# Third block's feed-forward in one block, with gates for eight tiles at a time

**Trace summary.** One profiled execution on the slowest core, in us unless ns is written; L12 is line 12 of the kernel. 1 busy time (PEld: TensorE's weight loads), 2 busy tenths in 40 slices (PEclk: granted clock), 3 DMA queues, 4 the chain that ended last, 5 costly groups with the idle time before them and its releaser, 6 DMA issues. The chain is left out here.

```text
span 1814.5 us, 28465 instructions
## 1 busy us (share of the span) xinstructions
PE 1480.9 (82%) x8632; PEld 1094.7 (60%) x8632; DVE 1032.7 (57%) x2508; ACT 805.3 (44%) x1905; POOL 485.8 (27%) x717
## 2 busy tenths in 40 slices
PE   4648999789999999556599986865567739999997
PEld 3537888667777777423477764541343527667665
DVE  3766888865555555578666655545666523333332
ACT  3223444465555555456555544325546612332331
POOL 0532222263333433100264420000000442222222
PEclk9668999989999999889799999955888759999999
DMA  7141000019500000000000000013000651111110
GB/s 258 47 128 35 23 23 23 4 36 290 128 1 1 1 1 1 35 0 0 3 1 1 1 1 23 1 50 139 1 0 1 222 197 42 48 48 50 46 47 6
DMA packets 64019, 89.26 MB, mean 49 GB/s; under 512 B 7056, under 2 KB 55072, under 8 KB 62880
## 3 DMA queue, kind: packets, MB, share of 16 engines
q1 hardware_dynamic: 58624, 75.08, 13.5%
q0 software_dynamic: 5280, 12.74, 2.1%
HBM read 56.09 MB, written 33.54 MB: 49 GB/s over the span
## 5 line engine op out<-in xcount | busy, mean ns | idle before, releaser
L1218 POOL TENSOR_SCALAR XT<-XT,l1x_rs 128x256 f32<-128x256 f32 x256 | 117.8, 479 | 191.0 <-DVE l1x_rs L1130 191.0
L1134 DVE TENSOR_REDUCE l1x_nmax<-bank 128x2 f32<-128x512 f32 x128 | 87.4, 684 | 110.5 <-PE bank L982 110.5
L1075 ACT ACTIVATE XT<-bank,l1x_nmax 128x256 f32<-128x256 f32 x256 | 118.7, 471 | 68.5 <-DVE l1x_nmax L1134 68.5
L2227 PE MATMUL bank<-l3x_wu,XT 128*128 x312 | 142.6, 601 | 0.8 <-ACT XT L2261 0.6
L2236 PE MATMUL bank<-l3x_wd,CT 128*128 x624 | 141.4, 380 | 1.7 <-DVE CT L2304 1.6
L994 PE MATMUL bank<-ident,XT 128*128 128x128 f32 x768 | 120.7, 280 | 8.9 <-POOL XT L1218 3.3
L2236 PEld LDWEIGHTS bank<-l3x_wd,CT 128*128 128x128 f32 x624 | 115.9, 191 | 16.5 <-issue 2.6
L789 DVE SCALAR_TENSOR_TENSOR X<-bank,l0f_gates,X 128x256 f32<-128x256 f32 x288 | 118.9, 474 | 0.0
L994 PEld LDWEIGHTS bank<-ident,XT 128*128 128x128 f32 x768 | 84.3, 140 | 42.6 <-POOL XT L1218 23.6
L2271 ACT ACTIVATE CT<-bank,l3x_b 128x128 f32<-128x128 f32 x156 | 44.5, 368 | 139.3 <-PE bank L2245 139.3
L1141 DVE COPY l1x_pt<-bank 128x512 f32<-128x512 f32 x128 | 87.8, 686 | 30.2 <-PE bank L994 30.2
(11 more groups left out here) (517 smaller groups left out, 3892.0 us busy)
## 6 DMA issues: line engine op xcount, KB each, us to landing
slots<-blank SPq DMA_DIRECT2D x9, 1987.5 KB, 22.8
l3x_wu<-in_L_ffn_W SPq DMA_DIRECT2D x8, 1024.0 KB
l3x_wd<-in_L_ffn_W SPq DMA_DIRECT2D x8, 1024.0 KB
XT<-slots SPq DMA_DIRECT2D x39, 132.5 KB, 2.1
qweights<-tern_q SPq DMA_DIRECT2D x3, 1024.0 KB, 3.9
l0e_wu<-in_L_ffn_upT SPq DMA_DIRECT2D x18, 128.0 KB, 2.1
l0e_wd<-in_L_ffn_downT SPq DMA_DIRECT2D x18, 128.0 KB, 2.1
X<-in_x SPq DMA_DIRECT2D x1, 2048.0 KB, 8.2
```

Source lines behind the costliest of these rows:

```text
L1075: act.activation(pr[n % 3][:, i, q, :], sc[(2 * n + i) % 3][:, q * S:(q + 1) * S], ACT.Exp, bias=nmax[:, n % 3, i, q:q + 1], accum_out=sum ...
L1134: dve.tensor_reduce(nmax[:, n % 3, i, :], sc[(2 * n + i) % 3][:].rearrange("p (q s) -> p q s", q=QT), AX, ALU.max, negate=True).then_inc(m ...
L1218: pool.tensor_scalar(t, t, rs[:, n % 3, i, q:q + 1], 1.0, ALU.mult, ALU.mult).then_inc(norm_ok, 1)
L2227: last = pe.matmul(up_b[half][:], xT[:, k, :], wu[:, ds(e * KD + k, 1), half * CH:(half + 1) * CH].rearrange("p a n -> p (a n)"), start=k ...
```

**Old kernel.**

- median of three runs: 1811.87 us (1810.94 to 1814.45)
- the profiled execution, its span: 1816.25 us, 1814.5 us
- mean granted clock of TensorE: 0.901 of full
- busy: TensorE / its weight loads: 1480.9 us (82%) / 1094.7 us (60%)
- busy: VectorE, ScalarE, GpSimd: 1032.7 us (57%), 805.3 us (44%), 485.8 us (27%)
- this stage (norm and feed-forward): from 1094 to 1210 us of the span

**Computes.**

```python
V = einsum('bsh,dh->bsd', layernorm(x), Wv) + bv          # 2048 x 256
Vf = V.reshape(-1, 256)
r = Vf @ Wg.T + bg                                        # 8 experts
pv = einsum('epd,nd->nep', Wp, Vf)
c = sqrt(sum(pv * pv, axis=-1)) / sqrt(8)
s = _ln(r, g_r, b_r) + sigmoid(alpha) * _ln(c, g_c, b_c)
topv, sel = top_k(s, 2)
w = softmax(topv, axis=-1)
for e in range(8):
    h = silu(Vf @ W1[e].T + b1[e])                        # 32 hidden
    out = h @ W2[e].T + b2[e]
    we = sum(where(sel == e, w, 0.0), axis=-1)
    delta = delta + out * we[:, None]
x = x + (Vf + delta)
```

**Change tried.** The norm moves into the block of the products; loads, turning and copying run there as well. The weights' arrival is waited for by each engine where it first uses them. All four chunks of V (`vT`), the first products' results (`r`), gates and hidden activations are kept, and the gates are computed for two halves of eight tiles. PSUM is divided anew: banks 0 and 1 hold V, banks 2 and 3 alternate for the tiles' products, banks 4 to 7 hold turned rows, and later banks 4 and 5 the outputs, banks 0, 6 and 7 the turned gates and hidden activations. TensorE does all first products, then for each chunk half of its outputs, the turning of the next chunk and the other half. Outputs are added to X after the gates of both halves. ScalarE now copies all of the turned hidden activations, into two alternating buffers. Lines that only size a buffer or load as before are left out.

```diff
--- before.py
+++ after.py
@@ -1423,165 +1423,247 @@
     NH = E * INNER
     N1 = E + NH + E * PROJ
     W = E + 8 - TOP
+    HALVES = 2
+    TH, CPH = NT // HALVES, NC // HALVES
     with ExitStack() as ctx:
         def sb(n, shape, dt=F32):
             return ctx.enter_context(nc.sbuf_tensor("l2f_" + n, shape, dt))
         wv, w1, w2 = sb("wv", [P, KD, D]), sb("w1", [P, KD, N1]), sb("w2", [P, KD, D])
         bv, b1, b2 = sb("bv", [P, KD]), sb("b1", [P, N1]), sb("b2", [E, D])
         gb, alpha = sb("gb", [P, 2, 2, E]), sb("alpha", [P, 1])
-        vT, r, pv2 = sb("vT", [P, 2, KD, CH]), sb("r", [P, TPC, N1]), sb("pv2", [P, TPC, E * PROJ])
-        css = sb("css", [P, TPC * E])
-        z, zc, mean, var = sb("z", [P, 2, TPC, E]), sb("zc", [P, 2, TPC, E]), sb("mean", [P, 2 * TPC]), sb("var", [P, 2 * TPC])
-        vals, top, rep = sb("vals", [P, TPC, W]), sb("top", [P, TPC, 8]), sb("rep", [P, TPC, W])
-        mask, ex, sm, we = sb("mask", [P, TPC, E]), sb("ex", [P, TPC, E]), sb("sm", [P, TPC, 1]), sb("we", [P, TPC, E])
-        hid, hT, weT = sb("hid", [P, TPC, NH]), sb("hT", [P, 2, CH]), sb("weT", [E, CH])
+        xn, vT, r = sb("xn", [P, 2, TPC, D]), sb("vT", [P, NC, KD, CH]), sb("r", [P, NT, N1])
+        pv2, css = sb("pv2", [P, TH, E * PROJ]), sb("css", [P, TH * E])
+        z, zc, mean, var = sb("z", [P, 2, TH, E]), sb("zc", [P, 2, TH, E]), sb("mean", [P, 2 * TH]), sb("var", [P, 2 * TH])
+        vals, top, rep = sb("vals", [P, TH, W]), sb("top", [P, TH, 8]), sb("rep", [P, TH, W])
+        mask, ex, sm, we = sb("mask", [P, TH, E]), sb("ex", [P, TH, E]), sb("sm", [P, TH, 1]), sb("we", [P, NT, E])
+        hid, hT, weT = sb("hid", [P, NT, NH]), sb("hT", [P, 2, 2, CH]), sb("weT", [E, 2, CH])
+        norm = Normaliser(K, "l2f_ln", ctx)
...
-        layernorm(K, "l2f_ln", load, have_stats=K.first < 5)
...
+        xn_ready, t_done, t_read = (K.sem("l2f_" + n) for n in ("xn", "tdone", "tread"))
...
+        LOADED = 16 * 8
         with nc.Block() as block:
+            @block.sync
+            def _(sp):
+                n = load_rows(sp, wv, a["L2_ffn_WvT"], loaded) + load_rows(sp, w1, a["L2_ffn_W1cat"], loaded)
...
+                assert n + 16 * len(small) == LOADED
+                sp.wait_ge(loaded, LOADED)
+
             @block.tensor
             def _(pe):
+                def turn_rows(c):
+                    pe.wait_ge(xn_ready, TPC * (c + 1))
+                    if c >= 2:
+                        pe.wait_ge(t_read, KD * (c - 1))
+                    for k in range(KD):
+                        for j in range(TPC):
+                            last = pe.transpose(bank[4 + c % 2 * KD + k][:, j * P:(j + 1) * P], xn[:, c % 2, j, k * P:(k + 1) * P], K.ident[:])
+                        last.then_inc(t_done, 1)
+
                 def first_products(c):
-                    if c >= 2:
-                        pe.wait_ge(added, TPC * (c - 1))
+                    pe.wait_ge(t_read, KD * (c + 1))
+                    if c:
+                        pe.wait_ge(v_ok, KD * c)
                     for m in range(KD):
                         for k in range(KD):
                             last = pe.matmul(bank[m][:], wv[:, k, m * P:(m + 1) * P], XT[:, k, c * CH:(c + 1) * CH], start=k == 0, stop=k == KD - 1)
                         last.then_inc(v_done, 1)
                     pe.wait_ge(v_ok, KD * (c + 1))
+                    for j in range(TPC):
+                        t = c * TPC + j
+                        if t >= 2:
+                            pe.wait_ge(r_ok, t - 1)
+                        for k in range(KD):
+                            last = pe.matmul(bank[2 + t % 2][:, 0:N1], vT[:, c, k, j * P:(j + 1) * P], w1[:, k, :], start=k == 0, stop=k == KD - 1)
+                        last.then_inc(s_done, 1)
+
+                def turn_hidden(c):
+                    pe.wait_ge(h_ok, c // CPH + 1)
+                    pe.wait_ge(v_ok, KD * NC)
+                    pe.wait_ge(t_read, KD * NC)
                     if c:
-                        pe.wait_ge(r_ok, TPC * c)
+                        pe.wait_ge(t_ok, 3 * c)
                     for j in range(TPC):
-                        for k in range(KD):
-                            last = pe.matmul(bank[2 + j][:, 0:N1], vT[:, c % 2, k, j * P:(j + 1) * P], w1[:, k, :], start=k == 0, stop=k == KD - 1)
-                        last.then_inc(s_done, 1)
-                first_products(0)
-                for c in range(NC):
-                    if c + 1 < NC:
-                        first_products(c + 1)
-                    else:
-                        pe.wait_ge(added, TPC * (NC - 1))
-                    pe.wait_ge(h_ok, c + 1)
-                    for j in range(TPC):
-                        pe.transpose(bank[0][0:E, j * P:(j + 1) * P], we[:, j, :], K.ident[:])
+                        pe.transpose(bank[0][0:E, j * P:(j + 1) * P], we[:, c * TPC + j, :], K.ident[:])
                     for k in range(2):
                         for j in range(TPC):
-                            last = pe.transpose(bank[6 + k][:, j * P:(j + 1) * P], hid[:, j, k * P:(k + 1) * P], K.ident[:])
+                            last = pe.transpose(bank[6 + k][:, j * P:(j + 1) * P], hid[:, c * TPC + j, k * P:(k + 1) * P], K.ident[:])
                     last.then_inc(turned, 1)
+
+                def outputs(c, half):
                     pe.wait_ge(t_ok, 3 * (c + 1))
-                    for j in range(TPC):
+                    if c:
+                        pe.wait_ge(added, TPC * (c - 1) + 2 * half + 2)
+                    for j in (2 * half, 2 * half + 1):
                         w = slice(j * P, (j + 1) * P)
-                        y = bank[j // 2][:, (j % 2) * D:(j % 2 + 1) * D]
-                        pe.matmul(y, weT[:, w], b2[:], start=True, stop=False)
+                        y = bank[4 + half][:, (j % 2) * D:(j % 2 + 1) * D]
+                        pe.matmul(y, weT[:, c % 2, w], b2[:], start=True, stop=False)
                         for k in range(2):
-                            pe.matmul(y, hT[:, k, w], w2[:, k, :], start=False, stop=False)
+                            pe.matmul(y, hT[:, c % 2, k, w], w2[:, k, :], start=False, stop=False)
                         for k in range(KD):
 
-                            last = pe.matmul(y[:, k * P:(k + 1) * P], vT[:, c % 2, k, w], K.ident[:], start=False, stop=k == KD - 1)
-                        last.then_inc(y_done, 1)
+                            last = pe.matmul(y[:, k * P:(k + 1) * P], vT[:, c, k, w], K.ident[:], start=False, stop=k == KD - 1)
+                    last.then_inc(y_done, 1)
+                turn_rows(0)
+                turn_rows(1)
+                pe.wait_ge(loaded, LOADED)
+                first_products(0)
+                turn_rows(2)
+                first_products(1)
+                turn_rows(3)
+                first_products(2)
+                first_products(3)
+                turn_hidden(0)
+                for c in range(NC):
+                    outputs(c, 0)
+                    if c + 1 < NC:
+                        turn_hidden(c + 1)
+                    outputs(c, 1)
 
             @block.scalar
             def _(act):
-                act.wait_ge(al, 1)
-                act.activation(alpha[:], alpha[:], ACT.Sigmoid).then_inc(sg, 1)
+                def copy_x(c):
+                    for k in range(KD):
+                        act.wait_ge(t_done, KD * c + k + 1)
+                        act.activation(XT[:, k, c * CH:(c + 1) * CH], bank[4 + c % 2 * KD + k][:], ACT.Copy).then_inc(t_read, 1)
 
                 def copy_v(c):
-                    if c >= 2:
-                        act.wait_ge(y_done, TPC * (c - 1))
                     for m in range(KD):
                         act.wait_ge(v_done, KD * c + m + 1)
-                        act.activation(vT[:, c % 2, m, :], bank[m][:], ACT.Identity, bias=bv[:, m:m + 1]).then_inc(v_ok, 1)
+                        act.activation(vT[:, c, m, :], bank[m][:], ACT.Identity, bias=bv[:, m:m + 1]).then_inc(v_ok, 1)
+
+                def root_css(h):
+                    act.wait_ge(css_ok, h + 1)
+                    act.activation(z[:, 1, :, :].rearrange("p t e -> p (t e)"), css[:], ACT.Sqrt, scale=1.0 / PROJ).then_inc(c_ok, 1)
+
+                def root_var(h):
+                    act.wait_ge(var_ok, h + 1)
+                    act.activation(var[:], var[:], ACT.Sqrt).then_inc(std_ok, 1)
+
+                def exp_silu(h):
+                    act.wait_ge(sh, h + 1)
+                    act.activation(ex[:], ex[:], ACT.Exp).then_inc(xp, 1)
+                    w = slice(h * TH, (h + 1) * TH)
+                    act.activation(hid[:, w, :], r[:, w, E:E + NH], ACT.Silu).then_inc(silu, 1)
+
+                def copy_turned(c):
+                    act.wait_ge(turned, c + 1)
+                    if c >= 2:
+                        act.wait_ge(y_done, 2 * (c - 1))
```

(155 more changed lines are left out.)

**Effect.** Run time went down by 0.74%.

The changed kernel takes 1801.43 us, the median of 11 runs (1790.82 to 1805.48); the kernel before, run beside it, took 1813.12 us (11 runs, 1810.43 to 1820.38). The ratio is 0.9926, with a 95% interval of 0.9906 to 0.9945: faster by 10 to 17 us. It lies inside the range of the prediction, 1787 to 1820 us, and 8 us above its figure.

A forecast was written before the change was run, and what follows sets the result against it. TensorE, 62.73 of 76.00 us busy, and the ring's waits were taken to bound the stage. Gains of 28.0 us less 7.4 us of costs gave 20.6, taken as 19: 1793 us, range 1787 to 1820.

The forecast's parts named there:

- Earlier first products: At the stage's start: without the barrier at 1105.95, TensorE's first products start about 3.8 us earlier.
- what was forecast elsewhere: Between the first products: the turning of chunks 2 and 3 moves there and costs 2.2 us of TensorE.
- Waits of the ring: TensorE's waits for added outputs (3.0 us), turned hidden copies (4.6) and gated activations (7.2) fall out, 14.8 us together.
- 2.6 us of new wait: Ahead of the outputs: TensorE waits about 2.6 us for the first turned hidden copy.
- The half clock of the last chunk: Last turn and outputs, 1186.61 to 1206.6, about 18.8 us busy at half clock; at full clock 9.4 us shorter.
- New wait at the third chunk's products: Third products wait about 1.2 us while VectorE chooses for eight tiles and cannot empty their two banks.
- the banks' term: At the third products: about 1.2 us of waiting for two banks that VectorE cannot empty.
- the sum: Whole stage: 28.0 us of gains less 7.4 us of new costs is 20.6 us, taken as 19.
- the rival: A new wait before the outputs halves the clock for sixteen output tiles: about 34 us lost, 1826 us; slower had chance 0.16.
- 1.4 us wait for banks at the second chunk's outputs: Second chunk's outputs: TensorE waits about 1.4 us for banks that VectorE frees only after the second half's gates.

The follow-up runs named there:

- the first fill: The kernel before with ten extra TensorE products in its wait for the last chunk's gates; 1810.93 us against 1812.78 us, ratio 0.9996.

**Why the prediction was right, and where its terms were off.**

The kernel is faster because TensorE, which bounds this stage, no longer goes round a ring of gates, turns, outputs and additions for each chunk. Between the first product and the end of the outputs it waited 18.4 us before (3.6 for the copy of V, 7.2 for the gated activations, 4.6 for their turned copies, 3.0 for added outputs) and 8.4 us after (5.9 for the copy of V, 2.4 for the turned copies). In the longest of the old waits, 4.9 us ahead of the last chunk's turn, the granted clock fell to half, and the last turn and outputs ran at it; with that wait filled by products whose results nobody reads the clock held and the stage took 8.7 us less. The stage went from 116.0 to 98.2 us in the two traces, the kernel by a ratio of 0.9926 (0.9906 to 0.9945), from 1813.12 to 1801.43 us.

- **Earlier first products, 3.8 us forecast.** Right: they start 8.0 instead of 11.8 us into the stage, 3.7 us less, the barrier replaced by a wait for the last weights, 1.06 us in this trace and 0.16 us in a second execution of the same kernel. It costs what was forecast elsewhere: the turning of two chunks, 2.1 us of TensorE, now lies between the products. With the norm alone put back into its own block the stage took 98.6 us, against 98.2 us: in the change as it is, the merge pays for itself and no more, as its copies in ScalarE's queue also lengthen the wait at the third chunk (3.58 against 2.07 us). Against the kernel with the Sigmoid moved (95.8 us), where that wait is 2.06 us, the separate block costs 2.8 us.
- **Waits of the ring, 14.8 us forecast.** The waits for added outputs, for the turned copies and for the gated activations are 3.0, 4.6 and 7.2 us before and 0, 2.4 and 0 after. The 2.4 us are the wait ahead of the first outputs, forecast as 2.6 us of new wait. Right in all three parts.
- **The half clock of the last chunk, 9.4 us forecast.** Right in kind and nearly in size where it is paid in full: with the 4.9 us wait of the kernel before filled by 4.46 us of such products, the granted clock stayed at 1.00 and the stage took 107.3 us, 8.7 us less. The forecast had halved the busy time at half clock; the four hidden products of an output tile took 2.08 us there against 1.13 at full clock, not quite twice. What the forecast did not weigh is that this price varies. In three profiled executions of the unchanged kernel the clock fell in that wait each time, but once it came back after some 10 us and the stage took 110.4 instead of 116.0 us. The trace that I predicted from was one of the dearer ones: its execution took 1816.25 us, 3 us above the median of 1813.12. Timed, the filled wait made the kernel 0.9962 (0.9943 to 0.9981) of before, about 7 us.
- **New wait at the third chunk's products, 1.2 us forecast.** This is the step that failed. The wait was put down to the two product banks, which VectorE cannot empty while it chooses for eight tiles. It was 3.58 us, where the other chunks have 0.78 us at that place, and what released TensorE is ScalarE's copy of V. The rows say why it was late:

```profile
1126.48 1.28 ACT L1573 ACT_TABLE_LOAD   x1
...
1127.99 1.28 ACT L1546 ACT_TABLE_LOAD   x1
...
1131.49 1.25 ACT L1542 ACTIVATE l2f_vT<-bank,l2f_bv 128x512 f32<-128x512 f32 x2
```

  A table load, the Sigmoid and the load for the roots run from 1126.48 to 1129.27. The first root follows, VectorE works 1.8 us on its result, the second root follows that, and V's copy stands behind them all in the same queue. With the Sigmoid moved to behind the first copies of V, that wait fell to 2.06 us, by the 1.5 us of one load and the Sigmoid, and the banks' wait showed behind it, at 1.06 us, near the forecast. So the banks' term was about right, and hidden in the changed kernel by a half clock that brought TensorE to the banks later. What the sum had at nothing was the copy of V in ScalarE's queue, 2.8 us more than at the other chunks: 1.5 for the Sigmoid and its load, 1.3 for the root's load, the roots and VectorE's steps between them. I had followed TensorE's and VectorE's order for the sum and ScalarE's only by halves. The Trainium skill, ScalarE: Activation LUTs, What ACT_TABLE_LOAD costs, gives a load as about 1283 ns and adds a drain of about 1380 ns to every switch of set. The trace agrees with the first (1.28 us, mean 1283 ns) and not with the second: two loads and the Sigmoid between them took 2.81 us, 1126.48 to 1129.29, which leaves no room for two drains.
- **Clock falls at the new waits: named as the rival, priced wrong.** The forecast had the clock full throughout, and as its strongest rival a fall that lasts through all sixteen output tiles and gives 1826 us. The clock did fall, behind the 3.58 us wait and again behind the 2.44 us wait, but came back after some 3 and 7 us with TensorE busy. The first fall stretched the third chunk's tile products from 4.68 to 6.37 us (1.7 us), the second stretched two output tiles and a turn from 5.6 to 8.8 us (3.2 us): 4.9 us in all, neither the 0 of the sum nor the 34 of the rival. The lines of the second, at half clock from 1151.80 to 1160.62 and at full clock from 1164.88 to 1170.45:

```profile
1151.80 0.69 PE L1509 MATMUL bank<-l2f_b,l2f_weT 8*128 8x256 f32 x2 [2.44 <-ACT l2f_hT L1564]
...
1160.62 0.69 PE L1509 MATMUL bank<-l2f_b,l2f_weT 8*128 8x256 f32 x2
...
1162.45 0.74 DVE L1644 TENSOR_TENSOR X<-X,bank 128x256 f32<-128x256 f32 x2
...
1164.88 0.69 PE L1509 MATMUL bank<-l2f_b,l2f_weT 8*128 8x256 f32 x2
...
1170.45 0.69 PE L1509 MATMUL bank<-l2f_b,l2f_weT 8*128 8x256 f32 x2
```

  Not all of the 4.9 us is lost, as TensorE at full clock would have come to banks that were not yet empty. With the Sigmoid early the first fall did not occur, and the stretch from the third chunk's V products to the fourth's took 11.50 us instead of 13.38: 1.5 us of that is the shorter wait for V's copy, and the clock is left with some 0.4 us.
- **The forecast 1.4 us wait for banks at the second chunk's outputs** did not show, and again the half clock hid it. VectorE had the first two additions done at 1163.2 and TensorE came at 1164.88; 3.2 us earlier, at full clock, it would have waited some 1.5 us, an estimate from these rows.
- **The sum.** 28.0 less 7.4 was forecast, rounded down to 19 us; in the traces the stage gave 17.8 us. That the two are so near is in part luck. Measured, the gains named are 3.7, 14.8 and 8.7 us, 27.2 together. The costs are 2.1 us of turning, 2.3 us more for the copy of V, 2.4 us for the first turned copy and 4.9 us of half clock, 11.7 together where 7.4 were forecast. That leaves 15.5 us. Another 0.7 us is a shorter end of the stage. The 1.6 us left are not shown by a run; an estimate from the rows accounts for them: where nothing is waited for, a group overlaps the next by 0.1 to 0.2 us (tile products of 4.68 us were followed after 4.52 us), and TensorE stops to wait 5 times in this stretch and not 14 times.

  The kernel's own gain, 10 to 17 us, tends to be smaller, for two reasons that the traces show and that do not belong to the schedule: the kernel before has a stage of 110.4 us in some executions, and the stages ahead of this one ended later, at 1097.9 and 1097.3 us in two executions of the changed kernel against 1094.2, 1092.8 and 1092.3 us in three of the kernel before. So the step from the stage's saving to the kernel's did not hold in full. The delay is there by the expert products of the first feed-forward, whose first results ScalarE reads at 149.9 and 150.3 us against 145.5 to 146.7 us and whose code is the same. Kernels with only a few products added to the old stage show it too (148.0 and 149.5 us), so the new schedule is not needed for it. Its cause stays open.

Batching has a share of its own: with gates for four tiles at a time in the new order, the stage took 104.5 us, so the opened ring and the single block keep 11.5 of the 17.8 us; the rest needs larger rounds, or an order in which V's copy does not queue behind the roots of the chunk before (TensorE waited up to 6.49 us for it). A second order was not tried, and the 8.7 us over the 95.8 us (eight tiles, the Sigmoid early in both) are what batching is worth in that order of instructions, at most, and not its price in general.

**What to carry to other kernels.**

When stages of one engine go round a ring (products wait for outputs of an earlier chunk, outputs for its gates), sum that engine's releaser rows by line: here 14.8 us of waits were read from three rows, and they went but for 2.4 us, which had been forecast as a wait of the new order. But walk the new order on every engine's queue, also on one that is busy 44% of the time: here a Sigmoid, two table loads and two roots stood ahead of the copy that TensorE needed. And price a wait of TensorE with the clock behind it, as a span of outcomes, from more than one profiled execution of the same kernel. When a wait shows only after another was removed, ask whether a slower clock had hidden it.

**What the runs showed of the hardware.**

- After the same 4.92 us wait, in the same kernel, the granted clock of TensorE stayed at 0.50 (1.2 GHz) through 16 us of unbroken outputs in two profiled executions and was back at 1.00 (2.4 GHz) some 4 us into them in a third. In the changed kernel it came back each time, some 3 or 7 us after falling. The Trainium skill, TensorE: Matmul & The Clock Gate, Part 1: The HAM clock gate, says that how many slow products a kernel has at its start differs from run to run; the traces here agree and show such a difference in the middle of a kernel, as 5.6 us of one stage (110.4 against 116.0 us).
- The length of a wait alone does not say whether the clock falls. Behind waits of 2.06 and 2.07 us ahead of the third products it held in one kernel (the Sigmoid moved ahead) and fell in another (the norm in a block of its own); with gates for four tiles it held behind a wait of 3.13 us and fell behind one of 1.63 us, 8 us later. In the 4.92 us wait it fell in all three executions traced, behind the 2.44 us wait ahead of the first outputs in all four.
- A ScalarE table load took 1.28 us, and switching to the Sigmoid and on to the root cost 2.81 us with both loads and the Sigmoid in it (1126.48 to 1129.29).
- A float32 product of a 512-column part keeps TensorE busy for 0.88 us (ten in 8.75 us, five in 4.46 us), and shows as two records of the trace. I had taken a record for a product, which made the first fill twice too long.
